# Two attention stages: where reciprocals stand in VectorE's program, and which engine writes the ones of the key rows

## What was changed

The trips at which a reciprocal may stand now exclude not only those followed within three trips by a bank near the diagonal, but also those followed within three trips by a read of sums. GpSimd writes both halves of the ones. VectorE's memsets at the start are replaced by four of one column, which only raise the semaphores, and the reciprocals and divisions of the "late" steps are left out in the first group, where nothing precedes them.

```diff
+    reads = {(t + DEPTH) % T for t in ended}
+    busy = [is_near[t] or t in reads for t in range(T)] * 2
     def invert_trip(s):
         last = ended[s + 2] if s + 2 < QC else T
-        return next((t for t in range(ended[s] + DEPTH + 1, last) if not any((is_near * 2)[t + 1:t + 4])), last)
+        return next((t for t in range(ended[s] + DEPTH + 1, last) if not any(busy[t + 1:t + 4])), last)
...
-    quiet = [t for t in range(DEPTH, T) if not any((is_near * 2)[t + 1:t + 4])]
+    quiet = [t for t in range(DEPTH, T) if not any(busy[t + 1:t + 4])]
...
-            sp.wait_ge(divided, LATE + n + 1)
+            sp.wait_ge(divided, n + 1)
...
-                                pe.wait_ge(ones_ready, load_order.index(first_of_chunk[bank]))
-                                pe.wait_ge(ones_set, load_order.index(first_of_chunk[bank]))
+                                pe.wait_ge(ones_ready, 2 * load_order.index(first_of_chunk[bank]))
...
             for i, c in enumerate(load_order[1:]):
-                nc.gpsimd.memset(k_split[c][HALF + SHIFT_ROW:HALF + LAST_TERM, :, :].bitcast(F32), 1.0).then_inc(ones_ready, 1)
-                pool.wait_ge(ones_ready, i + 1)
+                for odd in range(2):
+                    nc.gpsimd.memset(k_split[c][odd * HALF + SHIFT_ROW:odd * HALF + LAST_TERM, :, :].bitcast(F32), 1.0).then_inc(ones_ready, 1)
+                    pool.wait_ge(ones_ready, 2 * i + odd + 1)
...
-            for c in load_order[1:]:
-                nc.vector.memset(k_split[c][SHIFT_ROW:LAST_TERM, :, :].bitcast(F32), 1.0).then_inc(ones_set, 1)
-            nc.vector.memset(inverse[:, :, :], 1.0).then_inc(widened, 1)
+            nc.vector.memset(scratch[:, 0:1], 1.0).then_inc(widened, 1)
+            nc.vector.memset(scratch[:, 1:2], 1.0).then_inc(out_read, 1)
             for b in range(2):
-                nc.vector.memset(out_sb[:, b, :], 1.0).then_inc(stored[b], 16)
-            for b in range(2):
-                dve.wait_ge(stored[b], 16)
+                nc.vector.memset(scratch[:, 2 + b:3 + b], 1.0).then_inc(stored[b], 16)
             dve.wait_ge(widened, 1)
-            nc.vector.tensor_copy(scratch[:, :], inverse[:, 0, 0:1]).then_inc(out_read, 1)
             dve.wait_ge(out_read, 1)
...
-                    for i, s in enumerate(late):
+                    for i, s in enumerate(late if follows else ()):
                         if t == late_trip[i]:
                             invert(g, s, 1)
                         if t == late_divide[i]:
-                            divide(g, s, i + 1)
+                            divide(g, s, i + 1 - LATE, i)
```

More of the change, by code:

```diff
@@ L844, in attend @@
             S.sem(x) for x in ("scores_ready", "exp_done", "tile_done", "out_read", "biased", "inverted", "divided", "ones_ready"))
-        weights, based, ones_set, widened = (S.sem(x) for x in ("weights", "based", "ones_set", "widened"))
-        scratch = S.sb("scratch", [P, 1])
+        weights, based, widened = (S.sem(x) for x in ("weights", "based", "widened"))
+        scratch = S.sb("scratch", [P, 4])
         block = ctx.enter_context(nc.Block())
@@ L997, in read_sums @@
                 dve.wait_ge(out_read, g * QC + (s + 2))
-                nc.vector.tensor_copy(scratch[:, :], out_sb[:, s % 2, 0:1])
+                nc.vector.tensor_copy(scratch[:, 0:1], out_sb[:, s % 2, 0:1])
                 nc.vector.stream_shuffle(inverse[:, s % 2, :], out_sb[:, s % 2, :], WIDEN).then_inc(widened, 1)
@@ L1003, in invert, with divide @@
                 nc.vector.reciprocal(inverse[:, s % 2, :], inverse[:, s % 2, :]).then_inc(inverted, 1)
-            def divide(g, s, done):
+            def divide(g, s, done, c):
                 dve.wait_ge(inverted, g * QC + done)
@@ L1008, in divide @@
                 if g == 1:
-                    c = done - 1
                     dve.wait_ge(weights, 48)
@@ L1082, in group @@
                         if divide_trip.get(s) == t:
-                            divide(g, s, LATE + s + 1)
-                    for i, s in enumerate(late):
+                            divide(g, s, s + 1, LATE + s)
+                    for i, s in enumerate(late if follows else ()):
                         if t == late_trip[i]:
@@ L1095, in _ @@
             dve.wait_ge(widened, GROUPS * QC + 1)
-            dve.wait_ge(ones_set, len(load_order) - 1)
             dve.wait_ge(based, QC)
```

## The computation

```python
dot = jnp.einsum('bhqd,bhkd->bhqk', q, k) / jnp.sqrt(jnp.float32(s))
att = jax.nn.softmax(dot, axis=-1)
out = jnp.einsum('bhqk,bhkd->bhqd', att, v)
...
attn = jnp.einsum('bhtd,bhsd->bhts', q, k) / scale
attn = attn + bias[None, :, :, :]          # -inf above the diagonal
attn = jax.nn.softmax(attn, axis=-1)
out = jnp.einsum('bhts,bhsd->bhtd', attn, v)
```

## Baseline

| what | layer a | layer b |
|---|---|---|
| median of 3 runs, us (both layers, whole kernel) | 3878.73 (3874.36 to 3879.27) | |
| profiled execution, us; its span | 3872.6; 3870.5 | |
| first instruction of VectorE in the attention stage, us | 149.90 | 2472.07 |
| ones of key rows, VectorE, 3 memsets, us each | 1.765 | 1.765 |
| ones of key rows, GpSimd, 3 memsets, us each (first start) | 1.799 (149.4) | 1.799 (2471.6) |
| memset of the inverses, us; of the sums' copies, two, us | 0.91; 1.03 | 0.91; 1.02 |
| reciprocals (128x512), count, us each | 32, 3.353 | 32, 3.353 |
| TensorE's wait for the copy of sums, us in total | 6.1 | 18.6 |

### One profiled run, no edit

The page is one execution under the profiler, slowest core; times in us unless marked ns, Lnnn a source line. Parts: engine busy times, 40 slices in busy tenths (PEclk is TensorE's granted clock), DMA queues, the critical chain, the costliest instruction groups (busy, mean ns, idle before and its releaser), DMA issues. The chain is left out here.

```text
span 3870.5 us, 58166 instructions
## 1 busy us (share of the span) xinstructions
PE 3480.6 (90%) x22104; PEld 1277.1 (33%) x22104; DVE 2469.9 (64%) x4806; ACT 2956.4 (76%) x3032; POOL 207.8 (5%) x177
## 2 busy tenths in 40 slices
PE   7699999999999999999992997699999989998298
PEld 4222222222232222222241553323322323334154
DVE  7676767767776676777676325566666665665632
ACT  4599999999999999999950114589989989994011
POOL 0000000000000000000000331000000000000043
PEclk9799999999999999999995998899999999999599
DMA  6700003000110003000021336711211212002143
GB/s 228 210 11 8 11 12 67 7 12 12 37 37 12 12 7 66 12 7 9 4 83 45 87 87 217 205 30 32 45 30 33 39 37 59 18 11 91 41 108 70
DMA packets 138767, 207.99 MB, mean 54 GB/s; under 512 B 19184, under 2 KB 85360, under 8 KB 136304
## 3 DMA queue, kind: packets, MB, share of 16 engines
q1 hardware_dynamic: 126192, 187.40, 17.7%
q0 software_dynamic: 12288, 16.79, 2.5%
HBM read 118.91 MB, written 76.55 MB: 50 GB/s over the span
## 5 line engine op out<-in xcount | busy, mean ns | idle before, releaser
L965 ACT ACTIVATE a_probs<-a_scores 128x1024 f32<-128x1024 f32 (+1 forms) x1764 | 1784.3, 1167 | 39.6 <-PE a_scores L937 38.5
L910 PE MATMUL a_sums<-a_probs,a_values 128*32 128x512 f32 x7760 | 1093.5, 606 | 9.5 <-DVE a_out_sb L996 6.1
L965 ACT ACTIVATE b_probs<-b_scores 128x1024 f32<-128x1024 f32 x936 | 953.0, 1177 | 73.6 <-PE b_scores L937 43.5
L937 PE MATMUL a_scores<-a_q_split,a_k_split 50*128 50x512 f32 x4096 | 847.1, 456 | 38.1 <-DMA a_q_split<-shift 25.6
L937 PEld LDWEIGHTS a_scores<-a_q_split,a_k_split 50*128 50x128 f32 x4096 | 381.4, 185 | 963.9 <-ACT a_probs L965 790.4
L910 PE MATMUL b_sums<-b_probs,b_values 128*32 128x512 f32 (+3 forms) x4496 | 578.1, 580 | 19.9 <-DVE b_out_sb L996 18.6
L937 PE MATMUL b_scores<-b_q_split,b_k_split 50*128 50x512 f32 (+3 forms) x2304 | 466.6, 448 | 64.1 <-ACT b_probs L965 39.1
L1049 DVE SCALAR_TENSOR_TENSOR a_powers<-a_powers,a_logs 128x512 f32<-128x512 f32 x648 | 444.7, 686 | 4.1
L937 PEld LDWEIGHTS b_scores<-b_q_split,b_k_split 50*128 50x128 f32 x2304 | 213.5, 187 | 552.7 <-ACT b_probs L965 471.0
L1071 DVE TENSOR_TENSOR b_scores<-b_scores,b_band 128x256 f32<-128x256 f32 (+2 forms) x560 | 180.3, 399 | 262.6 <-PE b_scores L937 262.0
L1031 DVE TENSOR_SCALAR a_logs<-a_scores 128x512 f32<-128x512 f32 x216 | 148.3, 687 | 239.8 <-PE a_scores L937 239.8
(11 more groups left out here) (345 smaller groups left out, 2857.1 us busy)
## 6 DMA issues: line engine op xcount, KB each, us to landing
qk_parts<-a_num SPq DMA_DIRECT2D x64, 256.0 KB, 3.9
qk_parts<-b_num SPq DMA_DIRECT2D x64, 256.0 KB, 3.3
a_k_split<-qk_parts SPq DMA_DIRECT2D x96, 128.0 KB, 4.4
a_w<-in_w SPq DMA_DIRECT2D x24, 512.0 KB, 5.3
b_k_split<-qk_parts SPq DMA_DIRECT2D x96, 128.0 KB, 4.8
b_w<-in_w SPq DMA_DIRECT2D x24, 512.0 KB, 5.2
values<-a_v SPq DMA_DIRECT2D x8, 1024.0 KB, 5.8
a_values<-values SPq DMA_DIRECT2D x16, 512.0 KB, 5.9
```

Source lines behind the costliest of these rows:

```text
L910: last = nc.tensor.matmul(sums[h * 2 * HD:(h + 1) * 2 * HD, lo:lo + w], values[:, k, h * 2 * HD:(h + 1) * 2 * HD], source[:, at:at + w], s ...
L937: last = nc.tensor.matmul(scores[t % DEPTH][:, at:at + w], k_split[k // KEYS][head_rows(h, ROWS), h // 2, k % KEYS * P:(k % KEYS + 1) * P] ...
L965: nc.scalar.activation(probs[t % ring][:, 0:n * QW], scores[t % DEPTH][:, 0:n * QW], ACT.Exp, scale=1 / LOG2E).then_inc(exp_done, 1)
```

## Expected

VectorE's program was taken to bound the kernel at the start of each attention. Gains of 3.3 us (layer a) and 6.6 us (layer b) sum to 9.9 us, less a little for late keys: about 3869.5 us, range 3863 to 3876 us.

## Timing with the edit

Change in run time: -0.23%.

Twelve runs of the changed kernel have a median of 3869.84 us (3861.26 to 3880.76), and twelve of the kernel before 3879.80 us (3868.69 to 3884.56). The ratio is 0.9977, with a 95% interval from 0.9966 to 0.9987: by the ratio some 9 us faster, between 5 and 13 us; the medians differ by 10.0 us.

What follows compares the result with a forecast made beforehand.

Steps and rivals of the forecast that it cites:

- late loads: Start of layer b: the second chunk of keys might land too late and take a little off the 9.9 us gain.
- Layer a: 3.3 us from TensorE's wait for the bank of sums: Start of layer a's attention: four small memsets release the bank before the first scores end, removing TensorE's 3.29 us wait.
- Layer b: 6.6 us from the first bias add: Start of layer b's attention: the first bias add could start near 2474 instead of 2480.67 us, taking 6.6 us off.
- GpSimd's longer writing adds nothing: Attention starts: GpSimd's six memsets of 1.80 us end some 11 us after they start and add nothing to the path.
- Leaving out the empty round: First group of heads: the reciprocals left out have idle time behind them, so dropping them gives nothing.
- The moved reciprocals keep their order: Layer b's reads of sums: the loop still puts the earlier step's reciprocal first, so same instruction order and no gain.
- One per group: Layer b: one reciprocal per group stands straight ahead of a read of sums, and TensorE waits for that read.
- a true exchange: Layer b: really putting the read ahead of the reciprocal would free up to 3.35 us, four times; not expected from this change.

## Afterwards

### Why the prediction was right on the time, and where it went wrong

The forecast was 3869.5 us: 9.9 us from two waits that go, less a little for late loads. Measured were 3869.84 us against 3879.80 us. That the two medians agree to half a microsecond is luck, as the runs of the changed kernel alone span 19.5 us; that the gain is about that size is not, as both waits went by nearly the forecast amounts.

**The main cause** is that VectorE's first useful work in each attention (in layer a the release of the bank of sums, in layer b the bias add) stood behind three memsets of ones. With only these memsets moved to GpSimd, and all else as before, the kernel took 3868.12 us against 3878.18 us (ratio 0.9978, 0.9965 to 0.9991), which is the whole gain; with all six on VectorE, and the rest of the change kept, it took 3888.32 us against 3879.94 us (ratio 1.0021, 1.0007 to 1.0034).

- *Layer a: 3.3 us from TensorE's wait for the bank of sums.* Right: the wait went from 3.29 us to nothing. The profiled step gained 5.4 us, because the clock there happened to rise from 1.2 to 2.4 GHz near 162 us instead of near 170 us; in the kernel with reads put ahead of reciprocals, whose start is the same, eight value matmuls from 161.5 us on still took 1.93 us where the changed kernel's took 1.08. So the 2 us beyond the wait are not put down to the change.
- *Layer b: 6.6 us from the first bias add.* Right in kind, a little too large: the add came 0.93 us after the first scores began, not about 0.5 us, and the lag shrank by 7.15 - 0.93 = 6.22 us, and TensorE's wait ahead of its second scores with it (from 8.30 to 2.08 us). The sum of both layers is 3.29 + 6.22 = 9.5 us. The prediction counted five memsets ahead of VectorE's first work; there were six, which changes nothing in its sum, as it was taken from the starts.
- *GpSimd's longer writing adds nothing, and late loads of the second chunk of keys might eat some of it.* The first holds: its six memsets ended 11.07 us after they began and no wait of TensorE for them is in the trace. The risk did not come true: in layer b's attention TensorE waits for a DMA once, before its first scores (18.5 us, 19.3 us before).
- *Leaving out the empty round (the first group's reciprocal and division with no step before them) gives nothing.* Right: with this alone the kernel took 3877.23 us against 3878.18 us (ratio 0.9993, 0.9983 to 1.0002), and VectorE only idled longer (7.14 us where it had idled 3.65 us).
- *The moved reciprocals keep their order.* Right: bias add, reciprocal of 3.34 us, read, and TensorE's wait of 1.43 us behind it stand as before. The new rule shuts out the three trips ahead of a read, but the read's own trip is free, and there the loop over steps puts the earlier step's reciprocal first.
- *"One per group", and a true exchange would free up to 3.35 us, four times.* This is the step that failed. It claimed one reciprocal per group straight ahead of a read in layer b; there are two, one at the read that ends block 1 and one at the read that ends block 0. The second is covered: VectorE idles behind it, 3.6 to 4.0 us in three groups until the store of an earlier step has landed, and 1.1 us in the fourth until the sums are done. And the exchange, with reads put ahead of reciprocals, made the kernel some 17 us slower than the changed kernel (3888.60 us; ratio to before 1.0022, 1.0010 to 1.0034). The price it gave, up to 3.35 us, is the reciprocal's own length, where TensorE's wait behind it was 1.43 us; what stands behind the reciprocal once it has moved, the copy that frees a bank of scores, was not reckoned with. TensorE's waits for that copy went from 3.1 to 16.7 us, with a lower clock behind them. The change itself made no exchange, so the miss left the forecast time untouched.

One thing stays open. Take as lags TensorE's first wait in layer a and the time from the first scores to the first bias add in layer b. With three of the six memsets of ones put back on VectorE these lags were 4.8 us shorter than before, which calls for a ratio of 0.9988. The kernel was first measured at 0.9976 (0.9965 to 0.9988) and then at 0.9987 (0.9975 to 1.0000); the first figure alone would have said that the ones don't matter. By the medians it beats its lags by 1 to 3 us. The runs of one kernel spread over 10 to 22 us, and no run shows whether this is more than that spread.

### What to carry to other kernels

Look at what an engine's program does before its first useful instruction in each stage: setup that feeds only later work cost nothing here on an idle engine (11.07 us of memsets on GpSimd), and up to its full time where another engine waits (3.3 us in one layer and 6.2 us in the other, of 6.3 us of memsets each), and the idle time's releaser says which of the two it is. A rule about where an instruction may stand is checked in the built order, not in the rule: here a new condition left every reciprocal where it was. And before an instruction is moved behind a read, ask what it then stands in front of.

### What the hardware showed beyond that

- A memset of 2x2048 float32 in VectorE reads 1.76 us, but the next one starts 2.14 us after it (2472.07, 2474.21), and 2.24 to 2.25 us in the kernel with six on VectorE and none on GpSimd; the rest is listed as idle time put down to issue. So three cost 6.3 us, from the start of the first to the start of what follows (2472.07, 2478.40), and not 5.3. The Trainium skill's page "VectorE: DVE Perf Modes", section "Zero memsets can be issued as uint32 (trn2)", says that a memset takes one cycle per element. At the 0.96 GHz that the Trainium skill's page "Trainium Kernel Development and Optimization", section "Quick Reference", states for VectorE that makes 2048 / 0.96 = 2.13 us, an estimate from the two pages: the trace agrees in the distance of the starts, not in the row's own length. The 128x1024 memset comes out shorter than that: 1024 / 0.96 = 1.07 us by the same estimate, and 0.97 us from its start to the next one's (156.22, 157.19).
- The memsets' time went by the elements in each partition and not by all their elements: 2x2048 read 1.76 us, and 128x1024, with 32 times the elements in all and half of them in each partition, 0.91 us.
- A stall cost more than its length here. After TensorE's wait of 3.57 us in the kernel with reads put ahead of reciprocals, eight value matmuls took 1.93 us at a granted clock of 0.50, which is 1.2 GHz, and 1.06 us again some 5 us later at 1.00, which is 2.4 GHz; the wait of 1.43 us in the changed kernel was followed by matmuls of 1.06 us. From read to read the four such steps took 39.2 to 39.9 us each at a granted clock of 0.91, against 33.9 to 36.6 us at 0.95 to 1.00 in the changed kernel.
